# The forward transform of a spectral layer moved into the convolution loop, and image loads over 128 partitions

**Profile.** How to read it: one execution, slowest core, us unless ns; L and a number is a source line. 1 busy time by engine, 2 the same in 40 slices (tenths; PEclk the granted TensorE clock), 3 DMA queues, 4 the chain that set the end, 5 groups by cost and what they waited for, 6 DMA issues and landing times. The chain is left out here.

```text
span 4658.3 us, 121171 instructions
## 1 busy us (share of the span) xinstructions
PE 4319.9 (93%) x40114; PEld 2689.2 (58%) x40114; DVE 2766.9 (59%) x4426; ACT 3312.9 (71%) x6225; POOL 1800.2 (39%) x2099
## 2 busy tenths in 40 slices
PE   4999999999999999999999999999678877999998
PEld 2545554454545555554454545445477777888887
DVE  4555555555555555555555555555589975565555
ACT  3878888787878878788787888778578876333333
POOL 4465564555555555554545556455300000000000
PEclk9999999999999999999999999999899999999999
DMA  5877777786778777777786777778799978999999
GB/s 143 199 175 180 186 195 174 174 197 170 184 182 193 178 179 185 184 188 181 176 199 167 187 186 189 172 174 196 242 367 342 340 277 347 390 404 400 394 401 381
DMA packets 676835, 1092.21 MB, mean 234 GB/s; under 512 B 117520, under 2 KB 548400, under 8 KB 616560
## 3 DMA queue, kind: packets, MB, share of 16 engines
q1 hardware_dynamic: 675952, 1090.82, 81.4%
q10 hardware_dynamic: 768, 0.26, 0.0%
HBM read 763.44 MB, written 327.43 MB: 234 GB/s over the span
## 5 line engine op out<-in xcount | busy, mean ns | idle before, releaser
L370 PE MATMUL bank<-ring_B,w_now 128*64 128x512 f16 (+1 forms) x14283 | 3112.1, 379 | 93.2 <-DVE w_now L580 47.0
L370 PE MATMUL bank<-ring_A,w_now 128*64 128x512 f16 (+1 forms) x14283 | 3112.2, 379 | 0.0
L370 PEld LDWEIGHTS bank<-ring_B,w_now 128*64 128x64 f16 x14283 | 1557.3, 110 | 1531.8 <-issue 55.9
L370 PEld LDWEIGHTS bank<-ring_A,w_now 128*64 128x64 f16 x14283 | 1558.5, 110 | 41.3
L593 DVE SCALAR_TENSOR_TENSOR ring_A<-bank,ring_A 128x512 f16<-128x512 f32 (+1 forms) x1027 | 697.7, 679 | 1193.3 <-ACT ring_A L438 1160.9
L308 ACT COPY ring_B<-ring_A 64x516 f32<-64x516 f32 x1590 | 988.2, 621 | 533.8 <-DVE ring_A L593 421.6
L310 ACT COPY ring_B<-ring_A 64x516 f32<-64x516 f32 x1059 | 658.5, 622 | 12.3
L438 ACT ACTIVATE ring_A<-bank 128x512 f16<-128x512 f32 (+1 forms) x1027 | 600.6, 585 | 48.3 <-PE bank L370 30.4
L743 POOL TENSOR_TENSOR ring_A<-xn,ring_A 128x512 f16<-128x512 f32 x515 | 581.5, 1129 | 94.6 <-POOL xn L741 93.8
L1414 PE MATMUL i_ob<-i_back,i_u 128*128 128x256 f32 x2048 | 530.3, 381 | 13.8 <-ACT i_u L1440 11.0
L1469 DVE SCALAR_TENSOR_TENSOR i_ot<-i_ob,i_bias_bc,i_xt 128x512 f32<-128x512 f32 x512 | 362.8, 747 | 299.4 <-DMA i_xt<-x 204.3
(11 more groups left out here) (160 smaller groups left out, 4470.7 us busy)
## 6 DMA issues: line engine op xcount, KB each, us to landing
f_xt<-x SPq DMA_DIRECT2D x128, 1024.0 KB, 7.3
i_xt<-x SPq DMA_DIRECT2D x128, 1024.0 KB, 16.5
out<-i_ot SPq DMA_DIRECT2D x128, 1024.0 KB, 14.1
st_in_A<-in_x SPq DMA_DIRECT2D x65, 1024.0 KB, 7.4
st_in_B<-in_x SPq DMA_DIRECT2D x65, 1024.0 KB, 7.7
x_in_A<-in_x SPq DMA_DIRECT2D x324, 192.0 KB, 3.9
res_A<-in_x SPq DMA_DIRECT2D x324, 192.0 KB, 5.1
res_B<-in_x SPq DMA_DIRECT2D x324, 192.0 KB, 5.0
```

The lines of the kernel that those rows point to most:

```text
L370: last = nc.tensor.matmul(dst[64 * half:64 * half + 64, 0:nb * IMG], w_now[n][:, w, 64 * dx:64 * dx + 64], r[side][:, kind, s0:s0 + nb, dx ...
```

**Old kernel.**

- median time of the runs: 4654.07 us
- span of the profiled execution: 4658.3 us
- TensorE busy: 4319.9 us, 93% of the span
- VectorE busy: 2766.9 us, 59%
- ScalarE busy: 3312.9 us, 71%
- GpSimd busy: 1800.2 us, 39%
- moved by DMA: 1092.21 MB, mean 234 GB/s
- idle time before the convolution matmuls (L370): 93.2 us

**Computes.**

```python
# x: (16, 32, 256, 256) float32
gap = gn(x).mean(axis=(2, 3))
coeff = softmax((relu(gap @ w_c1.T) @ w_c2.T).reshape(16, 32, 4) / 30, axis=2)
w1, w2, w3 = (einsum('boe,eoc->boc', coeff, w) for w in (weight1, weight2, weight3))
x1 = x + conv3x3(conv3x3(conv3x3(gn(x), w1), w2), w3)
X = hartley2d(gn(x1))                      # real - imag of fft2
Xc, Xrc = X[96:160, 96:160], flip_periodic(X)[96:160, 96:160]   # per image and channel
total = einsum('bixy,ioxy->boxy', (Xc + Xrc) / 2, weight) \
      + einsum('bixy,ioxy->boxy', (Xc - Xrc) / 2, flip_periodic(weight))
out = x1 + hartley2d(pad(total)) / 65536 + bias
```

**Modification.** The forward transform of image s-1 runs inside the convolution loop of image s, on the same engines' queues. A part's high half is made by GpSimd (`image_hi`), the low half and the take-over of `over_h`'s result by VectorE, the take-over of `over_w`'s result by ScalarE; TensorE does `over_w` and `over_h` after the third convolution of every third step. The scales of x1 are worked out per image, in the loop, with three small fp32 matmuls. The third convolution has one PSUM bank instead of two, to make room. The last image is transformed after the loop, on its own. `build_forward` is gone, and the weights of the first two mixing rounds are loaded in the mixing stage. x and the residual are loaded with one DMA per block over all 128 partitions (six of 128 KB) instead of one per row residue over 32 partitions (four of 192 KB).

```diff
-        bank = [[ps(f"bank{n}{i}", [P, 512]) for i in range(2)] for n in range(3)]
...
+        bank = [[ps(f"bank{n}{i}", [P, 512]) for i in range(2)] for n in range(2)]
+        bank.append([ps("bank20", [P, 512])] * 2)
         prep_ps = ps("prep_ps", [P, 512])
         prep_ps2 = ps("prep_ps2", [P, 512])
+        small_ps = ps("small_ps", [P, 512])
+        f_b = [prep_ps, prep_ps2]
...
             def load_x(buf, s, b0, n):
-                for q in range(Q):
-                    sp.dma_start(x_in[buf][q * C:(q + 1) * C, 0:n, :], xs(s, q)[:, bass.ds(b0, n), :]).then_inc(x_here[buf], 16)
+                for b in range(n):
+                    sp.dma_start(x_in[buf][:, b, :], xall[s, :, :, bass.ds(b0 + b, 1), :].rearrange("q c b w -> q c (b w)")).then_inc(x_here[buf], 16)
             def shifted(t, s, q, b0, n):
                 return t(s, 0)[:, bass.ds(b0, n), :] if q == 3 else t(s, q + 1)[:, bass.ds(b0 - 1, n), :]
             def load_res(buf, s, b0):
-                for q in range(Q):
-                    sp.dma_start(res[buf][q * C:(q + 1) * C, :, :], shifted(xs, s, q, b0, 6)).then_inc(res_here[buf], 16)
+                for b in range(6):
+                    sp.dma_start(res[buf][:, b, :], xmid[s, :, :, bass.ds(b0 + (b - 1), 1), :].rearrange("q c b w -> q c (b w)")).then_inc(res_here[buf], 16)
...
+            def load_image(f, n0, g):
+                sp.wait_ge(f_lo, n0 * 2 + (2 * g + 1))
+                sp.dma_start(f_xt[g % 2], xv[f, :, 4 * g:4 * g + 4, :]).then_inc(f_here[g % 2], 16)
...
+            def store_modes(f, n0, g):
+                sp.wait_ge(f_got, n0 + (g + 2))
+                sp.dma_start(f_d[:, :, 4 * g:4 * g + 4, :, f, :].rearrange("t m c r x -> (c r) (t m) x"),
+                             f_s[g % 2].rearrange("p t m x -> p (t m) x")).then_inc(f_out[g % 2], 16)
...
+            def x1_in_dram(s):
+                for k, n in (("C", 1), ("A", 5), ("B", 5), ("D", 1)):
+                    sp.wait_ge(stored[k], s * (64 * n) + 1)
...
+            def sample(s, half, forward):
+                snap = (lambda v: v) if isinstance(s, int) else sp.snap
+                nxt = snap((s + 1) % S)
+                n0 = snap(s * NCH)
+                sp.wait_ge(turned, s * 8 + 1)
...
+                if forward:
+                    f, fn = snap(s - 1), snap(s * 8 - 8)
+                    x1_in_dram(s)
+                    load_image(f, fn, 0)
+                    load_image(f, fn, 1)
+                for i in range(4):
+                    for g, buf in ((2 * i + 1, "A"), (2 * i + 2, "B")):
+                        if forward and i < 3:
+                            load_image(f, fn, g + 1)
                         sp.wait_ge(x1_ready, n0 + (3 * g + 1) + 1)
                         store_out(buf, s, 6 * g - 4)
                         sp.wait_ge(lo_ready[0], n0 + (3 * g + 3) + 1)
-                        load_x(buf, s, 6 * (g + 2), 6 if g == 7 else 4)
+                        load_x(buf, s, 6 * (g + 2), 6 if g < 8 else 4)
                         load_res(buf, s, 6 * (g + 2) - 4)
+                        if i < 3:
+                            sp.wait_ge(stat_read, s * 8 + g)
+                            load_stat(buf, nxt, g + 1)
+                        if forward and i:
+                            store_modes(f, fn, g - 3)
                         if g == 7:
                             for q in range(Q):
...
                 emptied = x1_ready if n == 2 else lo_ready[n + 1]
-                pe.wait_ge(emptied, (count if first else count - 1) + 1)
+                pe.wait_ge(emptied, (count if first or n == 2 else count - 1) + 1)
...
+            def over_h(g, n):
+                pe.wait_ge(f_lo, n * 2 + (2 * g + 5))
+                pe.wait_ge(f_yok, n + (g + 1))
+                for wc in range(2):
+                    for c in range(4):
+                        dst = f_b[wc][:, c * NH:(c + 1) * NH]
+                        for a in range(2):
+                            cols = slice(a * IMG + wc * P, a * IMG + (wc + 1) * P)
+                            nc.tensor.matmul(dst, f_xh[g % 2][:, c, cols], f_wave[:, 0, a], start=(a == 0), stop=False)
+                            nc.tensor.matmul(dst, f_xh[g % 2][:, c, cols], f_wave[:, 1, a], start=False, stop=False)
+                            last = nc.tensor.matmul(dst, f_xl[g % 2][:, c, cols], f_wave[:, 0, a], start=False, stop=(a == 1))
+                last.then_inc(f_yps, 1)
+            def over_w(g, n):
+                pe.wait_ge(f_yok, n + (g + 2))
+                pe.wait_ge(f_got, n + (g + 1))
+                for k in range(4):
+                    cs, wc = k // 2, k % 2
+                    last = nc.tensor.matmul(small_ps[:, 0:MW2], f_y[:, wc, cs].rearrange("p c k -> p (c k)"),
+                                            part_w(cs, wc), start=(k == 0), stop=(k == 3))
+                last.then_inc(f_ps, 1)
...
+            def middle(f):
+                pe.wait_ge(f_yok, f * 8 + 9)
+                pe.wait_ge(f_got, f * 8 + 9)
+                for wc in range(2):
+                    last = nc.tensor.matmul(small_ps[0:C, 0:MW2], f_y_mid[:, wc, :], part_w(0, wc), start=(wc == 0), stop=(wc == 1))
...
+            def image_mean(s):
+                pe.wait_ge(mid_got, s)
+                pe.wait_ge(sc_mean, s)
+                nc.tensor.matmul(small_ps[:, 0:1], groupq, mv1_now[:, 0:1], start=True, stop=True).then_inc(sc_gm, 1)
...
                     if t >= n:
                         conv(n, m, m % SLOTS, n0 + (t - n), m == 0)
                     if after[n] is not None:
-                        after[n][0](after[n][1])
+                        after[n]()
+            def transforms(fn, i):
+                over_w(-2, fn + i * 2)
+                over_h(-1, fn + i * 2)
+            def transforms_later(fn, i):
+                over_w(-1, fn + i * 2)
+                over_h(0, fn + i * 2)
...
+                            step(ni, t)
+                else:
+                    f, fn = snap(s - 1), snap(s * 8 - 8)
+                    step(n0, 2, (None, lambda: image_mean(s), None), weights=k1 + 1)
+                    for t in range(3, 9):
+                        step(n0, t, {3: (None, lambda: image_var(s), None), 4: (None, lambda: image_scale(s), None),
+                                     6: (None, None, lambda: over_h(0, fn))}.get(t, (None, None, None)))
+                    with pe.Fori(1, 4) as i:
+                        ni = pe.snap(n0 + i * 6)
+                        fi = pe.snap(fn + i * 2)
+                        for t in range(3, 9):
+                            step(ni, t, {3: (None, None, lambda: transforms(fi, 0)), 6: (None, None, lambda: transforms_later(fi, 0))
+                                         }.get(t, (None, None, None)))
...
+                def mean():
+                    if forward:
+                        pe.wait_ge(f_yok, fn + 8)
+                    group_mean(k1)
+                def first_moments():
+                    if forward:
+                        pe.wait_ge(f_got, fn + 8)
+                    moments(k1)
+                def last_modes():
+                    pe.wait_ge(lg_ready, k1 + 1)
+                    over_w(7, fn)
+                step(n0, 27, (None, mean, mean_and_transforms if forward else None))
+                step(n0, 28, (first_moments, None, None))
+                step(n0, 29, (lambda: hidden(k1), None, lambda: logits(k1)))
+                for t in range(30, NCH + 2):
+                    after = {31: last_modes, 33: lambda: middle(f)}.get(t) if forward else None
+                    step(n0, t, (None, None, after), weights=k1 + 2)
...
-                    ni = pe.snap(n0 + i * 6)
-                    for t in range(3, 9):
-                        step(ni, t)
-                step(n0, 27, (None, (group_mean, k1), None))
-                step(n0, 28, ((moments, k1), None, None))
-                step(n0, 29, ((hidden, k1), None, (logits, k1)))
-                for t in range(30, NCH + 2):
-                    step(n0, t, weights=k1 + 2)
+            sample(0, False)
+            with pe.Fori(1, S) as s:
+                sample(s, True)
+            image_mean(S)
+            image_var(S)
+            image_scale(S)
+            fn = 8 * (S - 1)
+            over_h(0, fn)
+            for g in range(7):
+                over_w(g, fn)
+                over_h(g + 1, fn)
+            over_w(7, fn)
+            middle(S - 1)
...
+            def take_modes(g, n, stored_before):
+                act.wait_ge(f_ps, n + (g + 2))
+                act.wait_ge(f_out[g % 2], stored_before + 1)
+                made = small_ps[:, 0:MW2].rearrange("p (t n) -> p t n", t=2)
+                nc.scalar.activation(f_s[g % 2][:, :, 0, :], made[:, :, 0:M], ACT.Copy, scale=1.0)
+                nc.scalar.activation(f_s[g % 2][:, 0, 1, :], made[:, 0, M:0:-1], ACT.Copy, scale=1.0)
```

(181 more changed lines are left out.)

543 lines of the change are left out of this document (180 added, 363 removed).

**Estimate beforehand.** The prediction took the convolution loop as bound by TensorE, busy 1552 of 1600 us. It summed 4654 - 490 + 365 + 60 + 10 = 4599 us, a little less likely: 4592 us, range 4545 to 4655.

**After the run.** The edit cost 30.6% of the run time.

The kernel after takes 6078.20 us, the median of four runs (6067.91 to 6093.27), against 4654.27 us (4653.11 to 4660.08) for the kernel before: 1.306 times as long, 95% interval 1.304 to 1.309. The forecast was 4592 us.

What follows compares the result with a forecast made beforehand.

Steps and rivals of the forecast that it cites:

- The new form of the loads lies off the path: In the convolution loop: the changed loads of x and the residual cost nothing, since TensorE hardly waits for x.
- the waits are placed two to three steps behind the work they wait for: In the convolution loop: waits come two to three steps after the awaited work, so few new stalls; no time given.
- The way in which the forecast said that it could be wrong: Loop: extra in-order queue links or fuller DMA queues stall TensorE 0.2 us in 495 steps; about 4700 us, slower chance 0.09.
- GpSimd and VectorE were said to have room: In the loop: VectorE at 57% takes 28 us more an image, GpSimd at 55% about as much; both fit.
- TensorE's added work in the loop: In the loop: 2.9 us a part, 348 us, plus about 1 us per image; some 365 us in all.
- The forward stage: Between last convolution, about 3320 us, and first mixing matmul, about 3810 us: the change removes some 490 us.
- one image: After the loop: the last image transformed alone, with two buffers and a chain of steps, gives back about 60 us.
- a loss in the mixing: In the mixing: 8 MB of weights no longer come early, in a DMA-bound stage; gives back about 10 us.
- One PSUM bank less for the third convolution: In the loop: the single bank leaves two convolutions, about 4 us, for one 0.7 us take-over.
- the sum of 4599 us: Whole kernel: 4654 - 490 + 365 + 60 + 10 us, with a little less held likely.

**Why the prediction was wrong.**

The forecast was 4592 us, faster than the kernel before (4654 us); the kernel after takes 6078 us.

The main cause of the slowdown is the new form of the loads of x and of the residual: each reads from a source whose outermost dimension has four steps, and it is served by four of the sixteen DMA engines. While only such loads were under way, the busy share of the DMA engines was 0.27 and they moved 94 to 96 GB/s, against 0.92 and about 240 GB/s with the old loads. At these rates the 0.79 MB of x of one round (six times 128 KB) take 8.3 instead of 3.3 us, an estimate. In the kernel before with the new loads alone, x was used 15.1 us after the round's store was issued, where it had been 9.5 us, and the round grew from 17.7 to 22.8 us. Swapping the two outer dimensions of the source, with number, size and partitions of the loads unchanged (the rows then land in other partitions), took 1031 us off (6078 to 5047 us); the old loads took 1046 us off (5032 us); the new loads put into the kernel before added 1013 us (4649 to 5663 us).

The second cause is the place of the image-part loads in SyncE's queue. Each waits for VectorE's low half of an earlier part and stood ahead of the loads of x. That low half comes one step of VectorE after the x1 chunk that this queue used to wait for (2075.6 against 2068.5 us in one round), so the loads of x started later in the six rounds of an image that have such a load. Behind the loads of x instead, it took 422 us off a kernel with the old loads (5032 to 4610 us), and 504 us off the kernel with the new ones (6078 to 5574 us). With both causes removed the kernel takes 4610 us.

Point by point:

- "The new form of the loads lies off the path, since TensorE hardly waits for x." This is the step that failed. That TensorE did not wait said nothing of how much later x could come. GpSimd already waited for x in the kernel before, for 947 us in all and up to 10.5 us at a time: x was used as soon as it landed, and x1, made from it, is what SyncE waits for before the next loads of x. In such a closed chain a later x lengthens the round by as much: with the new loads put into the kernel before, 1013 us over its 176 rounds, 5.8 us each. The price of the new loads was never put into the sum: it was taken as zero, with no duration or rate for a load of the new form.
- "the waits are placed two to three steps behind the work they wait for, so I expect few new stalls". This failed too, for 422 us. It left out the in-order queue of SyncE, where a wait of one stream holds up every load behind it. The way in which the forecast said that it could be wrong (more links between in-order queues, fuller DMA queues) was of the right family, but priced at 0.2 us a step: the misplaced load alone cost 422/495 = 0.85 us a step, and the loads 1046/495 = 2.1 us.
- GpSimd and VectorE were said to have room for the transform's vector work. This held: without the two faults TensorE is busy 1541 of 1600 us with that work in the loop, and with the high halves moved from GpSimd to ScalarE the kernel with the old loads gained only 58 us of 5032. But GpSimd's share was put too low, at about VectorE's 28 us an image: a high half takes 2.84 us, against 1.15 us on ScalarE in the kernel before, and the 240 of them 680 us, 45 us an image.
- TensorE's added work in the loop was put at 365 us, of which 348 for the parts at 2.9 us each. With both causes removed the loop grew by 374 us. That it is so near is in part luck: in one step a part took 2.6 us (2004.36 to 2006.92 us), or 307 us for 120 parts, and the sum is filled up by convolution matmuls that were busy 24 us longer (3136 against 3112 us) and had 45 us more idle time before them (138 against 93 us).
- The forward stage was put at 490 us, "from the last convolution, about 3320 us". 3319 us is the first matmul of that stage; the last convolution had ended at 3305 us, so the stage took 505 us.
- In its place one image was put at 60 us and a loss in the mixing at 10 us. Measured without the two faults: 89 us from the end of the loop to the mixing, the last 26 of them spent waiting for the mixing's weights, and 8 us less from there on, so 81 in place of 70 us.
- One PSUM bank less for the third convolution: no wait of TensorE for the take-over of x1 is among the waits of either kernel. It was not tried alone.

So the sum of 4599 us was that of the kernel without the two faults, which takes 4610 us, with terms that are off by 9 to 15 us each and partly cancel. The holes also cost clock: the same convolution matmuls were busy for 3406 us at a granted clock of 0.88, 3136 us at 0.98 without the faults. That part, 270 us, is inside the 1468 us and no third cause.

**What to carry to other kernels.**

Bytes and packet sizes do not price a load: look at the outermost dimension of both sides. With four steps a load had four DMA engines here, though it filled 128 partitions. "The bottleneck engine does not wait for it" is not slack; the slack is how long the data lay ready before its consumer took it. Here it was none: the consumer had been waiting for x all along. When a new stream goes into an in-order queue, list what each of its waits holds up behind it, and put the loads that feed the loop's head in front of it.

**What the runs showed of the hardware.**

- The share of busy DMA engines, averaged, went down (0.76 to 0.49 in the loop) as the DMA became the bottleneck: four busy engines look like an idle set.
- The residual loads on four engines, which stand behind six loads of x, held SyncE's queue for 1.07 us each at the least in one round, against 0.54 us for the same load with 32 outer steps and 0.32 us for an old one of 192 KB over 32 partitions. The loads of x ahead of them took 0.55 us at the least on four engines too, as with 32 steps: what was held longer were the loads behind others. The 8.2 us for six residual loads is about the time that their 0.79 MB take at 95 GB/s (8.3 us, an estimate).
- After a hole of 6.6 us TensorE's granted clock stood at 0.50 for some microseconds, and matmuls of 512 columns came every 0.43 instead of 0.22 us. In the loops with more holes the mean between 1500 and 3100 us was lower: 0.88 to 0.91 with the new loads, 0.96 with the old ones and the misplaced image part, 0.98 without both faults.
- GpSimd took 2.84 us for a scaling of 1024 columns to fp16 with one operation (a multiplication), but 0.77 us for 512 columns with two (multiplication and addition): nearly four times the time for twice the columns. Why was not tried.
